# First-layer sums by halves of the samples, the last tile by halves, and the last layer as a row

## What was changed

The first 15 chunks are read from the table itself (C0 = 15). The load of D1e moves to SyncE's queue, after block 8's scores; two slices of D1 (KNUM, KPOOL) go to a place of their own, D1m, which is free once the author ids are used up. The order of the tiles changes, and tile 5 (fields 10 and 11) comes last; its gathers are issued last, by quarters, with a semaphore for each half of the samples. `deep1` makes its sums in pieces of 256 samples. The last tile, the second layer and the last layer are worked for one half, then for the other. The last layer gives a row of 512 numbers in place of four columns, with the cross part added in PSUM by products with the identity, and the row is sent out as it is.

```diff
@@ -188,7 +188,8 @@
         numT = oh_lo[:, :, :, :].rearrange("p a b c -> p (a b c)").bitcast(F32)[0:19, 0:B]
         onesq = wq[:, 0, 0:P]
         xrow = h2[:, :, :].rearrange("p a b -> p (a b)")[:, 0:B]
-        finT = pen[0:Q, 0:P]
+        frow = h2[:, :, :].rearrange("p a b -> p (a b)")[0:1, B:2 * B]
+        D1m = idT[:, 0, 0:2 * B, :].rearrange("p v d -> p (v d)").bitcast(F32).rearrange("p (k n) -> p k n", n=H1)
         tvq = tv[:, :, :].rearrange("p (a b) e -> p b a e", a=2)
 
         def by_quarter(x):
@@ -202,6 +203,8 @@
         kA1 = ps[:, BK, P:P + HID]
         SET = (BZ2, BCN)
         DEEP = (BCN, BZ2)
+        deep = lambda h, m: ps[:, BZ1 + 2 * h + m // 2, HALF * (m % 2):HALF * (m % 2) + HALF]
+        deep_2 = lambda h, m: ps[:, DEEP[h], HALF * m:HALF * m + HALF]
 
 
         ld_hid, ld_cat, ld_ids, ld_w, ld_vec, ld_late = map(sem, [
@@ -212,6 +215,7 @@
         item_ok = sem("item_ok")
         ld_tid = sem("ld_tid")
         ld_d1e = sem("ld_d1e")
+        ld_d1m = sem("ld_d1m")
         ld_mrow = sem("ld_mrow")
         consts = sem("consts")
         sel_ok = sem("sel_ok")
@@ -270,7 +274,8 @@
         xs_ok = sem("xs_ok")
         v3_ok = sem("v3_ok")
         fin_ok = sem("fin_ok")
-        finT_ok = sem("finT_ok")
+        frow_ok = sem("frow_ok")
+        cats_half = sem("cats_half")
         bT = sem("bT")
         bT_mv = sem("bT_mv")
         pe_e = sem("pe_e")
@@ -297,14 +302,16 @@
         SOFT = 15
         NCOPY = 8
         CROWS = V // (NCOPY * P) * P
-        C0 = 12
+        C0 = 15
         assert 2 * SG * E * NT * 3 <= 2 * NHI * 3 * E and 6 * QL <= (NHI * 3 * E // 2) // NSL * NT
 
 
         KNUM, KATT, KPOOL, KMIX = F_NUM // P, F_ATT // P, F_POOL // P, F_MUL // P
-        ORDER = (0, 1, 2, 3, 4, KNUM, KPOOL, 5, KATT, 6, KMIX, 7, 8)
+        ORDER = (0, KNUM, 1, KPOOL, 2, 3, 4, 6, KATT, 7, KMIX, 8, 5)
         assert sorted(ORDER) == list(range(KT)) and NCAT == 18
         POS = {kf: i for i, kf in enumerate(ORDER)}
+        LAST = ORDER[-1]
+        assert M1 == 4 and M2 == 2 and Q == 4 and LAST < NCAT // 2 and NT + 2 == 2 * Q
 
 
         @block.sync
@@ -382,17 +389,26 @@
             with sp.Fori(0, NT) as i:
                 load_tag(i)
                 move_scores(i + 2, False)
-            with sp.Fori(NT + 2, NBLK) as b:
+            move_scores(2 * Q, False)
+            sp.wait_ge(pl_ok, Q)
+            sp.dma_start(D1e, D1[0:P * KE, :].rearrange("(k p) n -> p k n", p=P)).then_inc(ld_d1e, 16)
+            move_scores(2 * Q + 1, False)
+            sp.wait_ge(oh_ok, PB * 2 * Q)
+            for i, kf in enumerate((KNUM, KPOOL)):
+                sp.dma_start(D1m[:, i, :], D1[P * kf:P * kf + P, :]).then_inc(ld_d1m, 16)
+            with sp.Fori(2 * Q + 2, NBLK) as b:
                 move_scores(b, False)
 
 
             sp.wait_ge(pl_ok, 2 * Q)
-            sp.dma_start(D1l, D1[P * KE:, :].rearrange("(k p) n -> p k n", p=P)).then_inc(ld_late, 16)
+            sp.dma_start(D1l[:, 0:KNUM - KE, :], D1[P * KE:P * KNUM, :].rearrange("(k p) n -> p k n", p=P)).then_inc(ld_late, 16)
+            for kf in (KATT, KMIX):
+                sp.dma_start(D1l[:, kf - KE, :], D1[P * kf:P * kf + P, :]).then_inc(ld_late, 16)
             sp.dma_start(D2s, D2.rearrange("(k p) n -> p k n", p=P)).then_inc(ld_late, 16)
             sp.dma_start(D3s, D3.rearrange("(k p) n -> p k n", p=P)).then_inc(ld_late, 16)
             sp.dma_start(wh2, Wh[FEAT:, :].rearrange("(a n) o -> a (n o)", a=1).to_broadcast([P, H3])).then_inc(ld_late, 16)
-            sp.wait_ge(finT_ok, 1)
-            sp.dma_start(out.rearrange("(q p) -> q p", p=P), finT).then_inc(out_ok, 16)
+            sp.wait_ge(frow_ok, 2)
+            sp.dma_start(out.rearrange("(a n) -> a n", a=1), frow).then_inc(out_ok, 16)
             sp.wait_ge(out_ok, 16)
 
 
@@ -442,13 +458,18 @@
 
             pool.wait_ge(pl_ok, Q)
             pool.wait_ge(cat_ok, 1)
-            pool.dma_start(D1e, D1[0:P * KE, :].rearrange("(k p) n -> p k n", p=P)).then_inc(ld_d1e, 16)
+            def gather_field(f, q, done):
+                t = user_emb if f < NU else item_emb if f < NU + NI else ctx_emb
+                gather(base[:, q, E * f:E * f + E], t.rearrange("f v e -> (f v) e"), cat_x[:, f, q:q + 1], done)
+
             for f in range(NCAT):
-                if f == NU:
+                if f == NU or f // 2 == LAST:
                     continue
-                t = user_emb if f < NU else item_emb if f < NU + NI else ctx_emb
                 for q in range(Q):
-                    gather(base[:, q, E * f:E * f + E], t.rearrange("f v e -> (f v) e"), cat_x[:, f, q:q + 1], cats_got[f // 2])
+                    gather_field(f, q, cats_got[f // 2])
+            for q in range(Q):
+                for f in (2 * LAST, 2 * LAST + 1):
+                    gather_field(f, q, cats_got[LAST] if q < Q // 2 else cats_half)
 
 
         @block.tensor
@@ -696,21 +717,26 @@
                                             base[:, q, P * kf:P * kf + P], ident[:, :])
                 i.then_inc(bT, 1)
 
+            half = lambda h: slice(HALF * h, HALF * h + HALF)
+
             def deep1(kf):
                 n = POS[kf]
                 pe.wait_ge(bT_mv, n + 1)
                 if n == 0:
                     pe.wait_ge(ach, 2)
-                w = D1e[:, kf, :] if kf < KE else D1l[:, kf - KE, :]
+                if kf in (KNUM, KPOOL):
+                    pe.wait_ge(ld_d1m, 32)
+                elif kf >= KE:
+                    pe.wait_ge(ld_late, 96)
+                w = D1e[:, kf, :] if kf < KE else D1m[:, (KNUM, KPOOL).index(kf), :] if kf in (KNUM, KPOOL) else D1l[:, kf - KE, :]
                 for m in range(M1):
-                    i = mm(ps[:, m, :], w[:, P * m:P * m + P], baseT[:, kf, :], start=(n == 0), stop=(n == KT - 1))
-                    if n == KT - 1:
-                        i.then_inc(pe_e, 1)
+                    for h in range(2):
+                        mm(deep(h, m), w[:, P * m:P * m + P], baseT[:, kf, half(h)], start=(n == 0 and m % 2 == 0), stop=False)
 
             def cross(kf):
                 n = POS[kf]
                 r = 32 * (n % 4)
-                return mm(ps[r:r + 32, BWB, :], xw[:, kf, :], baseT[:, kf, :], start=(n < 4), stop=(n >= KT - 4),
+                return mm(ps[r:r + 32, BWB, :], xw[:, kf, :], baseT[:, kf, :], start=(n < 4), stop=(n >= KT - 5),
                           tile_position=(0, r))
 
             def transpose_att():
@@ -724,8 +750,6 @@
             base_tile(ORDER[0])
             m = 0
             for n in range(1, KT):
-                if ORDER[n] >= KE:
-                    pe.wait_ge(ld_late, 64)
                 if ORDER[n] == KATT:
                     transpose_att()
                     deep1(ORDER[n - 1])
@@ -746,29 +770,61 @@
             assert m == PB // 2
             pe.wait_ge(att_ok, HALF)
             for kf in ORDER[:-1]:
-                cross(kf)
-            base_tile(ORDER[-1])
-            deep1(ORDER[-1])
-            cross(ORDER[-1]).then_inc(x_ok, 1)
-            for m in range(M2):
+                i = cross(kf)
+            i.then_inc(x_ok, 1)
+
+            def last_tile(h):
+                pe.wait_ge(cats_got[LAST] if h == 0 else cats_half, 16 * Q)
+                for q in (2 * h, 2 * h + 1):
+                    i = nc.tensor.transpose(ps[:, BTR, P * q:P * q + P], base[:, q, P * LAST:P * LAST + P], ident[:, :])
+                i.then_inc(bT, 1)
+
+            def deep1_last(h):
+                pe.wait_ge(bT_mv, KT + h)
+                for m in range(M1):
+                    mm(deep(h, m), D1l[:, LAST - KE, P * m:P * m + P], baseT[:, LAST, half(h)],
+                       start=False, stop=(m % 2 == 1)).then_inc(pe_e, 1)
+
+            def deep2(h):
                 for kf in range(M1):
-                    if m == 0:
-                        pe.wait_ge(ach, 2 + kf + 1)
-                    i = mm(ps[:, DEEP[m], :], D2s[:, kf, P * m:P * m + P], g1[:, kf, :], start=(kf == 0), stop=(kf == M1 - 1))
-                i.then_inc(pe_e, 1)
-                if m == 0:
-                    pe.wait_ge(x_mv, 1)
-                    for q in range(Q):
-                        i = mm(ps[:, BWB, 4 * q:4 * q + 4], xrow[:, P * q:P * q + P], xsum[:, :], start=True, stop=True)
-                    i.then_inc(xs_ok, 1)
+                    pe.wait_ge(ach, 2 + (M1 + M2) * h + kf + 1)
+                    for m in range(M2):
+                        i = mm(deep_2(h, m), D2s[:, kf, P * m:P * m + P], g1[:, kf, half(h)],
+                               start=(kf == 0 and m == 0), stop=(kf == M1 - 1 and m == M2 - 1))
+                        if kf == M1 - 1:
+                            i.then_inc(pe_e, 1)
+
+            def head(h):
+                row = ps[0:1, (BTR, BWB)[h], 0:HALF]
+                pe.wait_ge(ach, 2 + (M1 + M2) * h + M1 + 1)
+                mm(row, v3[:, 0:1], g2[:, 0, half(h)], start=True, stop=False)
+                for q in range(2):
```

(61 more changed lines are left out.)

## The program it belongs to

```python
# B=512 samples, L=200 history items, E=64, tables of V=12500 rows; P=128
hist_emb = item_emb[0][hist_ids]                       # 512 x 200 x 64
attn_in = concat([q, hist_emb, q - hist_emb, q * hist_emb])
score = mlp3(attn_in, A1, A2, A3); w = softmax(mask(score))
hist_att = (w * hist_emb).sum(1)
author_pool, tag_pool = mean_pool(...), mean_pool(...)
base = concat([18 gathered fields, 3 numeric parts, hist_att,
               author_pool, tag_pool, target * hist_att, target - hist_att])  # 512 x 1664
for k in range(3): xl = base * (xl * cross_w[k]).sum(-1) + cross_b[k] + xl
deep = relu(relu(base @ D1 + d1) @ D2 + d2) @ D3 + d3  # 1664 -> 512 -> 256 -> 256
return concat([xl, deep]) @ Wh + bh                    # 512 numbers
```

## Baseline

| | |
|---|---|
| time, median of 3 | 1145.35 us |
| time of the profiled execution | 1144.84 us |
| its span | 1143.0 us |
| PE (TensorE matmul) busy | 1048.8 us, 92% |
| POOL (GpSimd) busy | 850.0 us, 74% |
| ACT (ScalarE) busy | 755.0 us, 66% |
| DVE (VectorE) busy | 622.0 us, 54% |
| granted TensorE clock, mean | 0.971 |

### Its profile

How to read it: one execution, slowest core, us unless ns; L and a number is a source line. 1 busy time by engine, 2 the same in 40 slices (tenths; PEclk the granted TensorE clock), 3 DMA queues, 4 the chain that set the end, 5 groups by cost and what they waited for, 6 DMA issues and landing times.

```text
span 1143.0 us, 24230 instructions
## 1 busy us (share of the span) xinstructions
PE 1048.8 (92%) x7362; PEld 706.1 (62%) x7362; DVE 622.0 (54%) x1756; ACT 755.0 (66%) x1812; POOL 850.0 (74%) x883
## 2 busy tenths in 40 slices
PE   2349999999999999999999999999999999999798
PEld 1236667666676667666766577656766676657443
DVE  6155664666556663766465545656365646555311
ACT  1468886788658884888577666767478758766111
POOL 7687777777777777777777777777777777777771
PEclk9879999999999999999999899999999999989899
DMA  9851111111111111111111111111111111115631
GB/s 169 82 138 24 27 29 29 44 29 46 29 46 26 45 29 45 29 44 29 28 29 28 29 30 28 29 29 28 31 28 28 29 29 29 28 27 73 133 26 8
DMA packets 52448, 47.57 MB, mean 42 GB/s; under 512 B 19233, under 2 KB 36866, under 8 KB 52178
## 3 DMA queue, kind: packets, MB, share of 16 engines
q0 software_dynamic: 28240, 29.94, 15.4%
q1 hardware_dynamic: 21562, 12.57, 4.3%
q10 hardware_dynamic: 2504, 3.33, 1.0%
HBM read 45.37 MB, written 3.23 MB: 43 GB/s over the span
## 4 chain that ended last, share of the span: by engine, by line
POOL 40%; PE 35%; issue 14%; DMA 6%; ACT 3%; ACTq 1%; DVE 1%; POOLq 0%; SPq 0%; DVEq 0%
POOL emb L415 37%; PE ps L573 12%; PE ps L536 6%; PE ps L548 6%; DMA embT<-in_L_rec_item_emb 5%; PE ps L706 3%; POOL parts L415 3%; PE ps L558 2%; PE ps L582 2%; PE ps L524 2%; PE ps L598 1%; ACT h L853 1%; ACT idT L834 1%; PE ps L757 1%; DMA Wn<-in_L_rec_bc 0%
## 5 line engine op out<-in xcount | busy, mean ns | idle before, releaser
L415 POOL DMA_INDIRECT emb<-spare,istage x776 | 751.7, 969 | 240.8 <-issue 234.8
L573 PE MATMUL ps<-h,A2s 128*128 128x400 f32 x1024 | 410.2, 524 | 7.5 <-ACT h L870 6.4
L853 ACT ACTIVATE h<-ps,qbias 128x200 f32<-128x200 f32 x1024 | 353.7, 433 | 77.6 <-PE ps L536 77.6
L1132 DVE TENSOR_TENSOR oh_lo<-ps,idT 100x1024 bf16<-100x1024 bf16 x256 | 176.4, 689 | 240.2 <-PE ps L548 231.6
L573 PEld LDWEIGHTS ps<-h,A2s 128*128 128x128 f32 x1024 | 180.1, 196 | 106.0 <-issue 23.3
L548 PEld LDWEIGHTS ps<-oh_hi,oh_lo 100*128 100x128 bf16 x2048 | 180.7, 130 | 92.7 <-issue 78.9
L548 PE MATMUL ps<-oh_hi,oh_lo 100*128 100x98 bf16 x2048 | 218.3, 286 | 16.3 <-ACT cnt L863 16.0
L536 PE MATMUL ps<-embT,wq 64*128 64x200 f32 x2048 | 215.9, 349 | 10.3 <-issue 9.3
L870 ACT ACTIVATE h<-ps,vecT 128x400 f32<-128x400 f32 x256 | 153.8, 601 | 85.6 <-PE ps L573 85.5
L536 PEld LDWEIGHTS ps<-embT,wq 64*128 64x128 f32 x2048 | 174.5, 191 | 47.7 <-issue 29.8
L863 ACT ACTIVATE cnt<-ps 128x392 bf16<-128x392 f32 x256 | 129.3, 505 | 59.9 <-PE ps L548 51.7
(11 more groups left out here) (167 smaller groups left out, 501.5 us busy)
## 6 DMA issues: line engine op xcount, KB each, us to landing
emb<-spare,istage POOLq DMA_INDIRECT x776, 2.4
spare<-in_L_rec_item_emb ACTq DMA_DIRECT2D x8, 384.0 KB, 11.8
embT<-in_L_rec_item_emb SPq DMA_DIRECT2D x6, 448.0 KB, 22.1
cnt<-in_L_rec_item_emb SPq DMA_DIRECT2D x6, 448.0 KB
Sc<-srow SPq DMA_DIRECT2D x128, 3.1 KB
parts<-in_L_rec_D SPq DMA_DIRECT2D x1, 2048.0 KB, 11.9
parts<-in_L_rec_D POOLq DMA_DIRECT2D x1, 1280.0 KB, 6.7
parts<-in_L_rec_A SPq DMA_DIRECT2D x2, 256.0 KB, 6.7
```

The lines of the kernel that those rows point to most:

```text
L415: pool.indirect_dma_start(out=dst, out_offset=None, in_=table, in_offset=bass.IndirectOffsetOnAxis(ap=idx, axis=0)).then_inc(done, 16)
L573: i = mm(z2, A2s[:, c, :], h1[:, j % 2, c, :], start=(c == 0), stop=(c == HK - 1))
L853: i = nc.scalar.activation(h1[:, j % 2, m, L * h:L * h + L], ps[:, BZ1 + 2 * (j % 2) + h, L * m:L * m + L], ACT.Relu, bias=bias)
L1132: i = v.tensor_tensor(oh[0:LH, j % 2, :, :].rearrange("l v (m d) -> l v m d", d=2), kiota[0:LH, comp, 0:n].rearrange("l (m d) -> l m d", d ...
```

## Measured

Change in run time: -0.38%.

The changed kernel takes 1140.72 us (median of 20 runs, 1138.38 to 1146.82) against 1145.4 us (20 runs) for the kernel before: a ratio of 0.9962, 95% interval 0.995 to 0.9975, so 4.7 us less. The execution that was traced was the slowest of the 20 (1146.82 us), and its span, 1145.0 us, is longer than the 1143.0 us of before, so the two pages do not show the gain by themselves; a second trace of the same kernel, further down, has 1142.8 us.

The account below looks back on a forecast made before the run. Gather issue on GpSimd bounds most of the span, and work after the last gather bounds the end. 5.7 (start and D1e load) + 1 + 1 = 7.7 us, less about 0.7, gives 7 us: 1138.3 us, range 1134.5 to 1142.5.

Parts of the forecast that it names:

- The start, 4.5 us: GpSimd at chunk 15: six more gathers (7.5 us) cover the 4.50 us copy wait, GpSimd 4.5 us earlier, TensorE follows.
- The load of D1e off GpSimd, 1.2 us: On GpSimd: moving this load to SyncE takes away one 1.25 us issue; last gather near 1114.9 us, 5.7 us earlier.
- the filled hole: On TensorE near the end: tiles of numeric and pooled features fill the 5.87 us it stood for user fields.
- so TensorE keeps up: At the end: with the 5.87 us wait filled, only the crosses and the last tile remain after the gathers.
- The halves, 1 us: Last tile worked in two halves: gains about 1 us against the halves' own waits for ScalarE.
- The row, 1 us: Last layer: drops 16 small products (1.92 us), addition and transpose, adds about 1.2 us per half, one hidden; near 1 us gained.
- lands four gathers (5 us) ahead: Last tile: its first half arrives 5 us early, while TensorE finishes the tile before.
- Twice as many weight loads, 0.7 us: First-layer products on TensorE in 256-column pieces: doubled weight loads cost about 0.7 us, taken off the gain.
- the strongest way to the other side: TensorE's 256-column products at 0.30 us instead of 0.22: 17 us over 13 tiles, some 5 hidden, end 1150 us; slower 0.05.

Follow-up runs that it names:

- two products added: The changed kernel plus two unused products, 512 and 256 columns, where TensorE waits for VectorE's cross-sum copy and ScalarE's first-half copy: 1140.08 us, ratio 0.996.

## Looking back

### Why the prediction was right, and where its sum was wrong

The main cause of the measured 4.7 us is the start. GpSimd issues gathers without a pause, one each 1.25 us, and the changed kernel reads 15 chunks from the table itself before it needs the copy, in place of 12. With this one constant changed in the kernel before, the time fell from 1144.57 to 1140.9 us; with it put back in the changed kernel, the time was 1145.73 us and the gain gone. A third pair has the tail of before (what comes after the products of the first 12 tiles) and the new order: 1145.03 us at 12 chunks and 1138.84 us at 15. The three pairs give 3.7, 5.0 and 6.2 us. Only the first was timed in the same rounds; against the kernel before beside each of them, the other two pairs have ratios of 1.0011 and 0.9962, and of 1.0011 and 0.9954.

The forecast was 1138.3 us, 7 us less than before, from five terms: 4.5 us for the start, 1.2 for the load of D1e, 1 for the halves, 1 for the row, less 0.7 for weight loads.

**The start, 4.5 us: held, with some luck.** The prediction took the wait of 4.50 us from one trace, and that trace had the earliest landing of the five that can be read. In the traces with 12 chunks the wait was 4.50, 10.2 and 5.9 us, with 15 chunks 4.1, 0, 1.1, 0 and 0 us: the copy lands anywhere from 46 to 53 us, and GpSimd comes to chunk 15 near 49.5 us. So six more gathers, 7.5 us, do not always cover the wait, and where the copy lands late they save more than 4.5 us. What moves the landing is not shown. The edit touches nothing that runs before the copy is issued, yet ScalarE's queue took 8.50 us to issue the first eight pieces in the trace of before, 12.78 us in that of the changed kernel and 6.82 us in the kernel before with 15 chunks. The start of GpSimd's gathers for the fields shows what came of it:

| chunks from the table | first gather of the fields, us, one per trace |
|---|---|
| 12 | 1035.7, 1039.9, 1036.8 |
| 15 | 1033.1, 1029.7, 1029.2, 1027.3, 1028.8 |

TensorE followed, as the prediction said it would: it reached the first tile's transposes at 1061.79, 1068.75 and 1063.94 us with 12 chunks, and between 1055.96 and 1060.21 us in the traces with 15. It had idle time to give up: from 60 to 1030 us it waited 10.2, 14.4 and 11.3 us in all for gathers from the copy with 12 chunks, and 2.2 to 7.6 us with 15. There is little left of it, and the chain that ended last is on GpSimd for 27 to 40% of the span in the traces with 12 chunks and for 12 to 36% in those with 15, so a still earlier start need not give as much again.

**The load of D1e off GpSimd, 1.2 us, and the filled hole.** The step that failed is "so TensorE keeps up, and only the crosses and the last tile remain after the gathers". The prediction took the last gather as what the end hangs on. In the kernel before, TensorE had no wait for fields worth the name after one of 0.18 us at 1083.5 us: the end hung on the 36th of 68 gathers and on 59.5 us of work behind it. In the new order it hangs on the 60th, tile 8's, with two tiles' products, about 7 us, waiting behind its transposes. In the kernel with the new order and the tail of before, at 15 chunks, those fields were met at 1105.43 us, 78.1 us after the first gather of the fields, and the end came 30.0 us later. That is 108.1 us, where it was 107.3 us before. The time saved in the hole of 5.87 us came back as waits for later fields, 3.3 to 5.5 us in all in each trace with the new order, and in most of them as slow products behind these waits. From the issue of the last gather to the end of the span it was 23.3 us before, and 28.2 and 30.0 us in the two traces of the changed kernel.

What the loads and the order are worth in run time depends on the start. At 12 chunks, with these two changed and nothing else, the kernel took 1145.03 us against 1143.83 us: no gain. At 15 chunks the same two took it from 1140.9 to 1138.84 us, 2.1 us less. In the traces of that pair the first gather of the fields comes 2.4 us earlier with them (1027.3 against 1029.7 us), 1.2 us of which is the load of D1e that GpSimd no longer issues; from there to the end it is 108.1 against 107.6 us. So the 1.2 us of the load is borne out at 15 chunks, the order by itself is not, and why nothing of it is seen at 12 chunks stays open.

**The halves, 1 us: lost. The row, 1 us: about 0.6.** The step that failed is that the first half of the last tile "lands four gathers (5 us) ahead" and so gains. It lands ahead, but nobody waits for it: the last gather was issued at 1116.80 us, while TensorE was busy with the 12 tiles and their cross sums until 1121.4 us. So the halves had no wait to hide, and added three of their own: 0.81 us for VectorE's copy of the cross sums, which used to run beside the second layer, 0.47 us and 0.98 us for ScalarE's copies of the two halves. The last tile in one piece had one wait of 0.69 us. That is 1.6 us lost. The row gave some of it back: from the end of the second layer's last product to the issue of the output it was 3.1 us (1140.33 to 1143.45 us), with the columns 3.7 us (1137.69 to 1141.41 us). From the transposes of tile 8 to the end of the span, with the extra time of products at the low clock taken off, there is:

| trace | from tile 8 to the end, us | low clock, us | rest, us |
|---|---|---|---|
| changed | 33.9 | 3.1 | 30.8 |
| changed, a second trace | 35.4 | 1.7 + 2.8 | 30.9 |
| changed, 12 chunks | 32.2 | 1.4 | 30.8 |
| changed, two products added | 32.3 | 1.7 | 30.6 |
| tail of before, new order, 15 chunks | 30.0 | 0 | 30.0 |
| tail of before, new order, 12 chunks | 31.1 | 1.2 | 29.9 |

The third column is the excess over 7.05 us for two tiles and over 1.97 and 3.62 us for the first half. At equal clock the new tail is 0.6 to 1.0 us longer, about what the 1.6 us lost and the 0.6 us gained leave, and where the clock falls in it 3 us more. In run times the new tail costs 1.9 us at 15 chunks and 0.7 us at 12, a direction that the traces bear out. At 12 chunks the run times alone don't: both kernels have a ratio of 1.0011 to the kernel before beside them.

**Twice as many weight loads, 0.7 us: nothing.** Two tiles took 7.07 us with 32 weight loads in pieces of 256 columns and 7.03 us with 16 in pieces of 512. The Trainium skill, "TensorE: Matmul & The Clock Gate", section "Back-to-back issue gap", says that both the weight load and the product set the spacing in a stream; here, with f32 pieces of 256 columns at 0.22 us each, twice as many loads added 0.04 us to two tiles. So the strongest way to the other side, pieces held to 0.30 us by their weight loads and 1150 us in the end, was not there.

Together: the start gave 4 to 6 us. All the rest came to a gain of 0.2 us at 15 chunks (1140.72 against 1140.9 us) and a loss of 1.2 us at 12 (1145.73 against 1144.57 us), neither clear of the noise, where the forecast had 2.5 us for it. At 15 chunks it is two parts that cancel: 2.1 us won by the loads and the order, 1.9 us lost by the new tail. The forecast range and direction held because its largest term did.

Open stays how often the clock falls in the new tail. Both traces of the changed kernel have it, the one with 12 chunks has the same tail at the full clock, and the run with the two added products, whose trace has no fall, was only 0.6 us faster.

### What to carry to other kernels

Find the engine that never pauses and look for its one wait: a wait of a few microseconds at the start comes out of the end, even 1,000 us later, if the engines behind it have waits of their own to give up. Before making the last piece of data smaller or earlier, check that somebody waits for it; here the end hung on an earlier transfer and on the work queued behind it. A wait on a transfer that races with others should be judged by its landings in several traces and not by the one in a single trace; no run here read more than 15 chunks from the table. And two parts of a change that cancel look like parts that do nothing: at 15 chunks the loads with the order, and the new tail, showed what they were worth only once one of them was put back alone.

### What the runs showed of the hardware

The same transfers at the start land up to 7 us apart between executions: the copy of the table was there at 46 us in one trace and at 53 us in two, and the issue of its first eight pieces alone took 6.82 to 12.92 us. The DMA share was 0.8 to 1.2 in every stretch from 12 to 40 us. The Trainium skill, "DMA: Bandwidth & Descriptors", section "Queues, rings and completion order", says that each DMA engine takes turns between the queues that have work for it; three queues shared them here, but no run shows the turns themselves.

The granted clock fell after waits of very different length, and not every time. In the tail of the changed kernel it fell at 1124 us, after waits of 0.81 and 0.47 us with a microsecond of products of four columns and two transposes between them; in the trace with 12 chunks the same two waits left it up. In the trace of before, one wait of 0.69 us between wider work, at 1124.4 us, left it at 1.00. Behind the wait for tile 8's fields the products of two tiles took 8.26 to 8.76 us after waits of 2.10 to 2.71 us in four traces, against 7.03 us after one of 2.36 us and 7.07 us after one of 0.63 us.
